# A ring of sixteen experts' weights, loaded ahead of the expert loop, in place of a ring of four

## The edit

The buffers of the projection weights and of Q and K are allocated last and given back, and the same space then holds 14 gate-and-up and 9 down buffers; the other 2 and 7 lie in the space of the probabilities. The ring of weights has 16 places, that of rows still 4. SyncE loads the first 16 experts' weights at the point where it loaded 4; the reload of expert e + 14 is issued in step e, from e = 2 on, after the matmuls of expert e - 2. The loops over experts are written out on every engine, in place of loops of four experts a turn.

```diff
+        attention = ExitStack()
+
+        def early(name, shape, dt=f32):
+            return attention.enter_context(nc.sbuf_tensor(name, shape, dt))
+
...
-        wqkv_sb = [sb(f"wqkv_{part}", [P, KH, 3 * H], f32r) for part in ("high", "low")]
...
-        QT = sb("QT", [P, PAIRS, S], f32r)
-        KT = [sb("KTe", [P, PAIRS, S], f32r), sb("KTo", [P, PAIRS, S], f32r)]
...
         NR = 4
-        wgu_sb = probs[1][:, 0:NR * KH * 2 * F].rearrange("p (r k f) -> p r k f", r=NR, k=KH)
-        wd_sb = probs[1][0:FHP, NR * KH * 2 * F:NR * (KH * 2 * F + 2 * H)].rearrange("p (r c f) -> p r c f", r=NR, c=2)
...
+        wqkv_sb = [early(f"wqkv_{part}", [P, KH, 3 * H], f32r) for part in ("high", "low")]
+        QT = early("QT", [P, PAIRS, S], f32r)
+        KT = [early("KTe", [P, PAIRS, S], f32r), early("KTo", [P, PAIRS, S], f32r)]
+        hT = [KT[0][:, 0:KH, :], KT[0][:, KH:2 * KH, :]]
+        attention.close()
+        NW = 16
+        wgu_at = [sb(f"wgu_sb{n}", [P, KH * 2 * F])[:, :] for n in range(NW - 2)]
+        wd_at = [sb(f"wd_sb{n}", [FHP, 2 * H])[:, :] for n in range(NW - 7)]
+        wgu_at += [probs[1][:, n * KH * 2 * F:(n + 1) * KH * 2 * F] for n in range(2)]
+        wd_at += [probs[1][0:FHP, 2 * KH * 2 * F + n * 2 * H:2 * KH * 2 * F + (n + 1) * 2 * H] for n in range(7)]
+        assert len(wgu_at) == NW and len(wd_at) == NW
+        wgu_sb = [w.rearrange("p (k f) -> p k f", k=KH) for w in wgu_at]
+        wd_sb = [w.rearrange("p (c f) -> p c f", c=2) for w in wd_at]
...
-            def load_gate_up(e, r):
-                sp.dma_start(wgu_sb[:, r, :, :].rearrange("p k f -> p (k f)"),
-                             wgu[bass.ds(e, 1), :, :].rearrange("e p f -> p (e f)")).then_inc(wgu_loaded[r], 16)
-
-            def load_down(e, r):
-                sp.dma_start(wd_sb[:, r, :, :].rearrange("p c f -> p (c f)"),
-                             wd[bass.ds(e, 1), :, :].rearrange("e p f -> p (e f)")).then_inc(wd_loaded[r], 16)
+            def load_gate_up(e):
+                sp.dma_start(wgu_at[e % NW], wgu[e, :, :]).then_inc(wgu_loaded[e % NW], 16)
+
+            def load_down(e):
+                sp.dma_start(wd_at[e % NW], wd[e, :, :]).then_inc(wd_loaded[e % NW], 16)
 
             def load_rows(e, r):
-                sp.dma_start(xe[:, r, :], slots_dram[bass.ds(e * CAP, CAP), :]).then_inc(xe_loaded[r], 16)
+                sp.dma_start(xe[:, r, :], slots_dram[e * CAP:e * CAP + CAP, :]).then_inc(xe_loaded[r], 16)
...
-            for e in range(NR):
-                load_gate_up(e, e)
-                load_down(e, e)
+            for e in range(NW):
+                load_gate_up(e)
+                load_down(e)
             sp.wait_ge(dispatched, B * TB * TOPK * 16)
             for e in range(NR):
                 load_rows(e, e)
             store_base(Phase("last"), B)
 
 
-            def next_gate_up(e, r):
-                sp.wait_ge(gu_full, e + 1)
-                load_gate_up(e + NR, r)
-
-            def next_down(e, r):
-                sp.wait_ge(d_full, e + 1)
-                load_down(e + NR, r)
-
-            def next_rows(e, r):
-                sp.wait_ge(xt_full, e + 1)
-                sp.wait_ge(weight_ready, e + 1)
-                load_rows(e + NR, r)
-
-            next_rows(0, 0)
-            next_rows(1, 1)
-            next_gate_up(0, 0)
-            next_gate_up(1, 1)
-            with sp.Fori(0, E // NR - 2) as i:
-                for r in range(NR):
-                    next_gate_up(i * NR + (r + 2), (r + 2) % NR)
-                    next_down(i * NR + r, r)
-                    next_rows(i * NR + (r + 2), (r + 2) % NR)
-            for e in range(E - 2 * NR, E - NR):
-                if e + 2 < E - NR:
-                    next_gate_up(e + 2, (e + 2) % NR)
-                next_down(e, e % NR)
-                if e + 2 < E - NR:
-                    next_rows(e + 2, (e + 2) % NR)
+            for e in range(E):
+                if e + NR < E:
+                    sp.wait_ge(xt_full, e + 1)
+                    sp.wait_ge(weight_ready, e + 1)
+                    load_rows(e + NR, e % NR)
+                if e >= 2 and e - 2 + NW < E:
+                    sp.wait_ge(gu_full, e - 1)
+                    load_gate_up(e - 2 + NW)
+                    sp.wait_ge(d_full, e - 1)
+                    load_down(e - 2 + NW)
...
-            for e in range(NR):
-                add(e, e)
-            with pool.Fori(1, E // NR) as i:
-                for r in range(NR):
-                    add(i * NR + r, r)
+            for e in range(E):
...
-                pe.wait_ge(wgu_loaded[r], (e - r) * (16 // NR) + 16)
+                pe.wait_ge(wgu_loaded[e % NW], e // NW * 16 + 16)
                 for k in range(KH):
-                    last = mm(bank(1, r % 2)[:, 0:2 * F], xeT[:, r % 2, k, :], wgu_sb[:, r, k, :], start=k == 0, stop=k == KH - 1)
+                    last = mm(bank(1, r % 2)[:, 0:2 * F], xeT[:, r % 2, k, :], wgu_sb[e % NW][:, k, :], start=k == 0, stop=k == KH - 1)
...
-                pe.wait_ge(wd_loaded[r], (e - r) * (16 // NR) + 16)
+                pe.wait_ge(wd_loaded[e % NW], e // NW * 16 + 16)
                 pe.wait_ge(y_ready, e + (2 * FREE - 1))
                 for k in range(2):
-                    last = mm(bank(3, r % 2)[:, 0:H], eactT[:, r % 2, k, :], wd_sb[:, r, k, :], start=k == 0, stop=k == 1)
+                    last = mm(bank(3, r % 2)[:, 0:H], eactT[:, r % 2, k, :], wd_sb[e % NW][:, k, :], start=k == 0, stop=k == 1)
...
-            with pe.Fori(0, E // NR - 1) as i:
-                for r in range(NR):
-                    rows_transposed(i * NR + (r + 3), (r + 3) % NR)
-                    hidden(i * NR + (r + 2), (r + 2) % NR)
-                    hidden_transposed(i * NR + (r + 1), (r + 1) % NR)
-                    outputs(i * NR + r, r)
-            for e in range(E - NR, E):
+            for e in range(E):
```

More of the change, by code:

```diff
@@ L181, in sandwich_kernel @@
         ks = sb("ks", [P, 2, PAIRS, P], f32r)
-        QT = sb("QT", [P, PAIRS, S], f32r)
-        KT = [sb("KTe", [P, PAIRS, S], f32r), sb("KTo", [P, PAIRS, S], f32r)]
-        hT = [KT[0][:, 0:KH, :], KT[0][:, KH:2 * KH, :]]
         V = sb("V", [P, TB, NH * (HD + 1) + HD])
@@ L273, in sandwich_kernel @@
         xe_loaded = [sem(f"xe_loaded{r}") for r in range(NR)]
-        wgu_loaded = [sem(f"wgu_loaded{r}") for r in range(NR)]
-        wd_loaded = [sem(f"wd_loaded{r}") for r in range(NR)]
+        wgu_loaded = [sem(f"wgu_loaded{r}") for r in range(NW)]
+        wd_loaded = [sem(f"wd_loaded{r}") for r in range(NW)]
         const_ready, pool_init = sem("const_ready"), sem("pool_init")
@@ L480, in add @@
                 pool.wait_ge(y_ready, e + (1 + 2 * FREE))
-                if not (isinstance(e, int) and e < 2):
+                if e >= 2:
                     pool.wait_ge(acc_added[r % 2], e * 8 - (r % 2) * 8)
@@ L486, in add @@
                     y[:, r, :], None, compute_op=ALU.add).then_inc(acc_added[r % 2], 16)
-            for e in range(NR):
-                add(e, e)
-            with pool.Fori(1, E // NR) as i:
-                for r in range(NR):
-                    add(i * NR + r, r)
+            for e in range(E):
+                add(e, e % NR)
             for b in (2, 3):
@@ L1345, in meta @@
                 dve.wait_ge(xe_loaded[r], (e - r) * (16 // NR) + 16)
-                if not (isinstance(e, int) and e < NR):
+                if e >= NR:
                     dve.wait_ge(acc_added[r % 2], (e - r) * 8 - (NR // 2 - 1 - r // 2) * 16)
```

## The program it belongs to

```python
B, S, H = 4, 512, 256;  E, K, F = 32, 4, 176;  FS = 704;  CAP = 128
x = x + _layernorm(attention(_layernorm(x)))
inp = x; x = w_norm * (x * rsqrt(mean(x * x) + 1e-6))
probs = softmax(x @ w_router); w_topk, sel = top_k(probs, K)
buf[e, pos] = x[token]                  # the first CAP rows of each expert
g = jnp.einsum('ech,ehf->ecf', buf, w_gate)
u = jnp.einsum('ech,ehf->ecf', buf, w_up)
y = jnp.einsum('ecf,efh->ech', silu(g) * u, w_down)
out = zeros.at[token].add(y * w_topk)
out = out + sigmoid(x @ w_shared_gate) * (silu(x @ sw_gate) * (x @ sw_up) @ sw_down)
x = inp_before + _layernorm(inp + out)
```

## The kernel as it stood

| what | value |
|---|---|
| median of three runs | 599.5 us (597.22 to 599.89) |
| profiled execution, span | 596.8 us |
| TensorE matmul busy | 485.9 us, 81% |
| VectorE busy | 354.4 us, 59% |
| ScalarE busy | 261.9 us, 44% |
| GpSimd busy | 195.4 us, 33% |
| DMA traffic | 52.18 MB, mean 87 GB/s |
| chain that ended last | TensorE 35%, DMA 16%, VectorE 13%, issue 10% |

### Its profile

How to read it: one execution, slowest core, us unless ns; L and a number is a source line. 1 busy time by engine, 2 the same in 40 slices (tenths; PEclk the granted TensorE clock), 3 DMA queues, 4 the chain that set the end, 5 groups by cost and what they waited for, 6 DMA issues and landing times.

```text
span 596.8 us, 9210 instructions
## 1 busy us (share of the span) xinstructions
PE 485.9 (81%) x2880; PEld 368.6 (62%) x2880; DVE 354.4 (59%) x1052; ACT 261.9 (44%) x484; POOL 195.4 (33%) x276
## 2 busy tenths in 40 slices
PE   1997988499998989999899989997898888888000
PEld 1785647487666879666688866686685555555000
DVE  5565744739859766867774977566512333333097
ACT  3534662244874236578403677622323433333012
POOL 6102230100333721134460123371370444455333
PEclk9957999689999999999999999998798999999655
DMA  8950000000000210000011000012406999997654
GB/s 282 360 204 0 2 1 1 1 1 0 1 2 10 101 59 0 0 0 0 34 60 36 1 1 1 2 39 75 121 16 184 245 256 263 248 262 170 130 186 141
DMA packets 38655, 52.18 MB, mean 87 GB/s; under 512 B 4295, under 2 KB 29677, under 8 KB 38496
## 3 DMA queue, kind: packets, MB, share of 16 engines
q1 hardware_dynamic: 30944, 43.27, 23.2%
q0 software_dynamic: 7680, 8.53, 7.2%
HBM read 32.25 MB, written 24.12 MB: 94 GB/s over the span
## 4 chain that ended last, share of the span: by engine, by line
PE 35%; DMA 16%; DVE 13%; issue 10%; POOL 5%; ACT 2%; DVEq 0%; POOLq 0%; SPq 0%; ACTq 0%
DMA acc_dram<-act_sb,tok 14%; PE ps L517 8%; POOL slots_dram L435 5%; PE ps L557 5%; PE ps L581 5%; PE ps L604 3%; PE ps L593 3%; PE ps L730 2%; PE ps L537 2%; PE ps L630 2%; PE ps L559 2%; DVE stats L1044 1%; PE ps L635 1%; DMA slots_dram<-xn,slot 1%; PE ps L766 1%
## 5 line engine op out<-in xcount | busy, mean ns | idle before, releaser
L1179 DVE TENSOR_REDUCE mx<-ps 128x4 f32<-128x1024 f32 (+2 forms) x96 | 95.6, 1040 | 27.8 <-PE ps L559 27.6
L457 POOL TENSOR_SCALAR_AFFINE_SELECT probs<-probs 128x256 f32<-128x256 f32 x128 | 50.6, 408 | 148.8 <-ACT probs L885 134.4
L435 POOL DMA_INDIRECT slots_dram<-xn,slot x64 | 63.0, 985 | 37.6 <-issue 26.4
L484 POOL DMA_INDIRECT acc_dram<-act_sb,tok x32 | 49.6, 1550 | 62.2 <-DMA acc_dram<-act_sb,tok 46.2
L885 ACT ACTIVATE probs<-ps 128x896 f32<-128x896 f32 x64 | 57.5, 917 | 15.6 <-PE ps L581 13.5
L557 PE MATMUL ps<-KTe,QT 128*128 128x256 f32 (+3 forms) x128 | 48.0, 382 | 0.6 <-ACT KTo L864 0.6
L557 PE MATMUL ps<-KTo,QT 128*128 128x256 f32 (+3 forms) x128 | 47.5, 378 | 0.0
L559 PE MATMUL ps<-tri_b,ident_b 128*128 128x128 bf16 (+2 forms) x176 | 46.3, 263 | 0.0
L766 PE MATMUL ps<-probs,act_sb 128*128 128x352 f32 x128 | 44.8, 474 | 0.5 <-ACT act_sb L975 0.5
L593 PE MATMUL ps<-probs,V 128*32 128x128 f32 (+3 forms) x512 | 40.3, 452 | 2.7 <-POOL probs L457 2.7
L975 ACT ACTIVATE act_sb<-ps,wn_sb 128x128 f32<-128x128 f32 x64 | 19.8, 363 | 49.4 <-PE ps L759 49.3
(11 more groups left out here) (171 smaller groups left out, 1076.0 us busy)
## 6 DMA issues: line engine op xcount, KB each, us to landing
probs<-in_wgu SPq DMA_DIRECT2D x32, 352.0 KB, 4.0
probs<-in_wd SPq DMA_DIRECT2D x32, 192.0 KB, 4.6
slots_dram<-probs SPq DMA_DIRECT2D x1, 4352.0 KB, 20.2
OT<-slots_dram SPq DMA_DIRECT2D x32, 136.0 KB, 3.1
acc_dram<-probs SPq DMA_DIRECT2D x1, 2176.0 KB, 24.2
acc_dram<-probs SPq DMA_DIRECT2D x4, 512.0 KB, 3.1
probs<-acc_dram SPq DMA_DIRECT2D x4, 512.0 KB, 7.1
out<-probs SPq DMA_DIRECT2D x4, 512.0 KB, 3.0
```

Source lines behind the costliest of these rows:

```text
L435: nc.gpsimd.indirect_dma_start(slots_dram, bass.IndirectOffsetOnAxis(ap=slot[:, t, k:k + 1].bitcast(u32), axis=0), xn[:, t, :], None, boun ...
L457: last = nc.gpsimd.affine_select(out=v, in_=v, compare_op=ALU.is_ge, fill=nothing, base=0, pattern=[[0, 2], [1, P]], channel_multiplier=-1)
L484: nc.gpsimd.indirect_dma_start(acc_dram[r % 2], bass.IndirectOffsetOnAxis(ap=tok[:, r:r + 1], axis=0), y[:, r, :], None, compute_op=ALU.ad ...
L1179: v.tensor_reduce(mx[:, t, 4 * c + heads[0]:4 * c + heads[0] + n], z, AX, ALU.max).then_inc(drained[ph.slot("max", c, i)], 1)
```

## On the chip

The edit saved 1.2% of the run time.

| what | before | after |
|---|---|---|
| median | 598.95 us, 4 runs | 590.5 us, 4 runs (589.91 to 593.49) |
| profiled execution, span | 596.8 us | 589.0 us |
| DMA traffic | 52.18 MB | 52.23 MB |
| TensorE matmul busy | 485.9 us | 483.9 us |

The ratio is 0.9876, with a 95% interval of 0.9847 to 0.9905: the kernel is 8.5 us faster by the medians and 7.8 us by the profiled executions. The median before is now that of four runs, 598.95 us, where the forecast started from that of three, 599.5 us.

The account below looks back on a forecast made before the run. The prediction took the DMA engines to bound the expert loop, with TensorE next. Four to five faster pairs gave 7 us, the loop's start 1.5 us, less 1 us ahead: 599.5 - 7.5 = 592 us, range 583 to 600.

Parts of the forecast that it names:

- The main cause: Expert loop: twelve experts' weights, 6.7 MB, move out of the DMA-held loop into the nearly idle stretch before it.
- Where the gain lies: Expert loop: pairs beside reloads stay at 6.5 us; only the next four to five drop to about 5 us, 7 us.
- The price ahead of the loop: Stretch before the expert loop: early weight loads delay what waits there by at most 1 to 2 us, counted as 1.
- the gain at the loop's start: Start of the expert loop: a further gain of 1.5 us, added to the 7 us of the later pairs.
- TensorE is busy all through the stretches ahead of the loop: Before the expert loop: what waits there waits for TensorE, so at most 1 to 2 us of delay is expected.
- The way to about 603 us: Before the loop: row loads, dispatch, instruction fetches queue behind 8.9 MB; loop some 6 us later, code stalls; slower: 0.11.
- Why the pairs beside reloads keep their pace: Expert loop, experts 2 to 17: DMA engines hold it; reloads move the same 544 KB an expert, so pairs stay 6.5 us.
- The floor: Expert loop: TensorE is the next limit, 12 matmuls an expert at 0.214 us each, 5.1 us a pair.
- The up to 17 us: Expert loop: most to gain if first pairs also run ahead, TensorE's 82 us against 99 us.

## Looking back

### Why the time came out as predicted, and where the account was off

**The main cause was right: twelve experts' weights left a loop that runs slower beside weight loads.** The time fell from 598.95 to 590.5 us. With the same sixteen buffers and written-out loops, but only four experts loaded ahead, the kernel took 599.38 us, a ratio of 1.001 (0.9981 to 1.0038) to the kernel before: the gain comes with the early loading, and the written-out loops and the place of the buffers bring nothing that shows. With no reload in the loop at all, experts 16 to 31 computing with the weights of the first sixteen, it took 579.69 us.

**Where the gain lies was right.** I had said that pairs of experts beside reloads keep their 6.5 us, and that only the four or five pairs that lose their reloads fall to about 5 us. Measured from add to add, the eight pairs up to the last reload took 6.64 us each, against 6.55 before, and gave back 0.7 us; the seven behind it took 33.1 us against 41.2, a gain of 8.1 us where I had put 7. Together that is 7.4 us of the 7.8 us between the two profiles.

**The price ahead of the loop, put at 1 us, and the gain at the loop's start, put at 1.5 us, did not show, so part of the match is luck.** The early loads filled the DMA engines from 415 to about 447 us, at 1.02 to 1.07 busy, and made a dispatch scatter take 6.7 us in place of 2.2. But the first transpose of the loop started at 451.32 us, against 451.43 before, because the scatters had slack; and the 2nd add came at 463.51 us against 463.61. A difference this small says little: two other kernels with the same sixteen early loads had their 2nd add at 462.29 and 463.19 us, one execution each, so terms of about a microsecond can't be told here. The 1.5 us had no row behind it. In the forecast the two terms nearly cancelled, to 0.5 us, so that missing both hardly touched the sum; that was luck. I had also said that TensorE is busy all through the stretches ahead of the loop. It is not: from 420 to 425 us it was busy for 2.10 of 5 us in the kernel before and for 2.15 in the changed one, so the early loads changed nothing there. The way to about 603 us that I had feared, with dispatch and rows queued behind the weights and the loop 6 us late, had its first half in the slower scatters and not its second. The slack is nearly used up, though: in the changed kernel the first expert's rows landed at 451.19 us and are what the loop's start waits for, while in the kernel without reloads, the same up to there, it waited for VectorE.

**Why the pairs beside reloads keep their pace was put too simply.** I had called the DMA engines the limit and taken the pace from the bytes of a pair. The same reloads spread over twelve pairs in place of eight should then have given pairs of 5.1 to 5.6 us. They took 6.37 us with the engines 0.86 busy, and the kernel took 593.8 us, no better than the change. What reloads in flight do is to stretch the other transfers: a scatter-add takes a median of 5.9 us beside reloads and 3.8 us without them, and each waits for the one before it on its accumulator. The 5.9 us and the 0.8 us until the next add starts make 6.7 us, beside the 6.64 us of a pair. TensorE itself never waited for weights in the loop; it waited for rows, 9.1 us in all from 470 to 548 us. With four accumulators, and so with adds that wait for the add four experts back, the pairs beside reloads fell from 6.64 to 6.16 us, with the DMA engines then 1.00 busy and moving 259 GB/s, against 0.95 and 249 GB/s in the changed kernel; with four accumulators and the spread reloads they fell from 6.37 to 5.78 us. So the chain of adds, stretched by the reloads, is a limit of the changed kernel. The DMA engines' throughput is likely the next one right behind it, by their share of 1.00; four accumulators only loosen the chain, as VectorE still waited for adds for 15.4 us from 465 to 515 us (32.0 us in the changed kernel), and no run takes it away beside reloads. With the spread reloads and four accumulators a pair stays 0.8 us above TensorE's 4.94. In that trace one late row load, with the lower clock behind it, made a gap of 6.5 us between two adds; how the rest divides was not tried.

The Trainium skill, DMA: Bandwidth & Descriptors, in Queues, rings and completion order, says that each DMA engine takes its queues in turn, a packet at a time. The traces agree as far as they go: the scatters and adds, on a queue of their own, were slowed by the weights' queue (2.2 to 6.7 us, 3.8 to 5.9 us) and not held until it was empty.

**The floor was near for the loop.** I had read 5.1 us a pair as TensorE's limit, from 0.214 us a matmul. Without reloads TensorE was busy for 10.00 of 10 us in every stretch from 460 to 530 us and a pair took 4.94 us. The up to 17 us that I had put as the most the change might bring did not come, because sixteen reloads are still made inside the loop, at the old rate for each expert. With no reload there the loop, from its 2nd add to its 32nd, took 74.1 us against 93.65 us in the kernel before.

### What to carry to other kernels

Weights that fit into space an earlier stage has left are worth loading in that stage's idle DMA time, and the gain is counted in the steps that then run with no load beside them, not in the bytes. Where a serial chain of small transfers sets the pace, do not count on spreading the remaining large loads thin: spread over twelve pairs in place of eight they gave 593.8 us against 590.5, though the DMA engines were less busy. Before loading more ahead, look at what else lands at the end of the idle time, here the dispatch and the first rows, which took up nearly all of the slack.

### What the runs showed of the hardware that was not expected

After a short stall TensorE could run at the lower clock, but other stalls of about the same size had no such end. In the kernel with the spread reloads and two accumulators, busy time by stretch of 2 us (columns as before; the column ahead of the DMA share is the granted clock):

```profile
core 0: us, PE busy (x) PEld busy (x) DVE busy (x) ACT busy (x) POOL busy (x), PEclk, DMA share, GB/s
...
486.00:488.00 2.00, 0.50 (x3) 0.24 (x3) 0.93 (x5) 0.32 (x1) 0.27 (x1) 1.00 0.48 104
...
490.00:492.00 2.00, 2.00 (x5) 0.99 (x4) 0.00 (x0) 0.57 (x2) 1.13 (x1) 0.50 1.08 253
...
494.00:496.00 2.00, 2.00 (x11) 1.43 (x11) 0.86 (x5) 1.23 (x4) 1.16 (x2) 1.00 1.04 293
```

and in the one with the spread reloads and four accumulators:

```profile
522.00:524.00 2.00, 0.50 (x3) 0.47 (x4) 0.00 (x0) 0.02 (x1) 1.24 (x1) 1.00 1.14 266
524.00:526.00 2.00, 2.00 (x5) 1.04 (x4) 0.29 (x3) 0.60 (x2) 0.31 (x1) 0.52 0.82 111
```

In the first, TensorE was busy for only 0.50 of the 2 us from 486 us on; from 490 to 492 us its granted clock was 0.50, the 1.2 GHz level, with 5 matmuls where the last row has 11, and it was back at 1.00 by 494 us. In the second, the steps of one expert's matmuls just behind the stall (from 523.50 us on) took 4.4 us, and the same steps 2.7 us from 506.28 us on, behind an earlier wait and at the full clock, so the dip cost about 1.7 us on top of the wait. The Trainium skill, TensorE: Matmul & The Clock Gate, in Part 1, says that the clock is gated and that activity releases the gate; the rows agree as to the return, which follows busy stretches. Which stall brings the fall they do not tell: the changed kernel's clock stayed at 1.00 in every stretch of 2 us from 462 to 540 us, though TensorE was busy for only 0.64 of the 2 us from 480 us on and for 0.56 from 486 us on.

The other surprise is that an indirect add has no single latency to plan with: the same 128 rows took 3.7 to 4.1 us in the kernel without reloads, and 3.8 to 7.2 us in the changed kernel, beside reloads, both between 460 and 516 us.
